# Norming the last stage's first chunk inside the scan, loading its weights raw, and moving a transform's butterflies to VectorE

### Which function is being tuned?

```python
# Mamba block
y = ssd_chunked(x, dt, A, Bs, Cs, D).reshape(b, l, D_INNER)
y = gated_rmsnorm(y, z, norm_w)          # y*silu(z), scaled by the row's rsqrt(mean square)
x = x + y @ W_out                        # W_out: 512 x 256
# gated MLP, last stage
xn = layernorm(x)                        # 2048 rows of 256
hidden = silu(xn @ W1.T) * (xn @ W3.T)   # W1, W3: 1024 x 256
x = x + fwht(hidden) @ W2.T              # W2: 256 x 1024; the kernel transforms W2 instead of hidden
```

### What was edited?

The last stage's first chunk is normed inside the scan's four draining steps: `rms` of its tiles, `mamba_out(0)`, the moments, the scaled rows and their transposes hang on those steps. The other chunks are scaled and normed between the steps of the MLP. W1 and W3 are loaded raw, in two halves of their columns, into a buffer of their own, and split by quarters by ScalarE and VectorE. The butterflies and the transform of W2 move from GpSimd and the first chunk to VectorE and the second chunk. Between the shared expert and the Mamba block, the first `xbc` product goes ahead of the last `down`, and the split of W_out goes behind the first convolution taps. Lines that are only "..." stand for parts left out.

```diff
             w2l = sb("w2l", [P, HT, DM], F32R, r)
             hh0 = sb("hh0", [P, HT, CH], F32R, r)
             hl0 = sb("hl0", [P, HT, CH], F32R, r)
+
+            def w1_raw_region(q):
+                return sb("w1_raw", [P, KT, 2, HID], F32, q)
+
+            w1_raw = region(w1_raw_region, 2 * KT * HID * 4)
+            w1l = sb("w1l", [P, KT, 2, HID], F32R, r)
             w1h = sb("w1h", [P, KT, 2, HID], F32R, r)
-            w1l = sb("w1l", [P, KT, 2, HID], F32R, r)
...
+            wv = [sb(f"wv{i}", [P, HT, DM], F32, r) for i in range(2)]
+            w2h = sb("w2h", [P, HT, DM], F32R, r)
+            hh, hl = zip((hh0, hl0), [sb(n, [P, HT, CH], F32R, r) for n in ("hh1", "hl1")])
+            h_act = [stage[i // 2][:, i % 2 * CH:(i % 2 + 1) * CH] for i in range(3)]
...
             mm, tr = nc.tensor.matmul, nc.tensor.transpose
-            pe.wait_ge(s_sadd, NT)
-            pe.wait_ge(s_sh, 3 * NC)
             wait_split(pe, W_OUT - 1)
...
             for c in range(NC):
                 pe.wait_ge(s_xTl, KT * (2 * NC + c + 1))
                 xbc(c, 0)
+                if c == 0:
+                    last_shared()
+                    pe.wait_ge(s_sadd, NT)
                 xbc(c, 1)
...
-            scan_loop(pe, ((3, pe_yT), (4, pe_project), (0, pe_segments), (1, pe_sums)))
+            scan_loop(pe, ((3, pe_yT), (4, pe_project), (0, pe_segments), (1, pe_sums)), {NT + 2: mlp_rows_T})
+
+        def mlp_rows_T(pe):
+            pe.wait_ge(s_ya, 3 * NT)
+            pe.wait_ge(s_S, NB + NT)
+            pe_norm(pe, 3 * NC)
...
-            wait_split(act, W_OUT)
             for c in range(NC):
                 raw(c, 0)
                 if c:
                     silu(c - 1, CONV_TILES - 1)
                 raw(c, 1)
+                if c == 0:
+                    split_high(act, W_OUT)
...
                 raw(c, 4)
+                if c == 0:
+                    wait_split(act, W_OUT)
...
-                      {NT + 1: mlp_weights_first, NT + 2: rms_sqrt})
-            for n in range(LOADS_C + 2, LOADS_D):
-                split_high(act, n)
-
-        def mlp_weights_first(act):
-            act.wait_ge(s_xw, NT)
-            act.wait_ge(s_xdt, NT)
-            act.wait_ge(s_xD, NT)
-            for n in range(LOADS_C, LOADS_C + 2):
-                split_high(act, n)
-
-        def rms_sqrt(act):
+                      {NT: rms_first_sqrt, NT + 1: mlp_first_sqrt, NT + 2: mlp_first_high})
+
+        def w1_quarter(q):
+            return (slice(None), slice(None), slice(None), slice(q * HID // 4, (q + 1) * HID // 4))
+
+        def w1_high(act, q):
+            act.wait_ge(s_w1ld[q // 2], 32)
+            nc.scalar.activation(w1h[w1_quarter(q)], w1_raw[w1_quarter(q)], ACT.Copy).then_inc(s_w1h, 1)
+
+        def w1_low(dve, q):
+            dve.wait_ge(s_w1h, q + 1)
+            part = w1_quarter(q)
+            nc.vector.tensor_tensor(w1l[part], w1_raw[part], w1h[part].bitcast(F32), ALU.subtract).then_inc(s_w1l, 1)
+
+        def rms_first_sqrt(act):
             act.wait_ge(s_rms, 1)
-            nc.scalar.activation(rms[:, 1, :], rms[:, 0, :], ACT.Sqrt).then_inc(s_rmss, 1)
+            nc.scalar.activation(rms[:, 1, 0:TPC], rms[:, 0, 0:TPC], ACT.Sqrt).then_inc(s_rmss, 1)
+
+        def mlp_first_sqrt(act):
+            norm_sqrt(act, 3 * NC)
+            for q in (0, 1):
+                w1_high(act, q)
+
+        def mlp_first_high(act):
+            act.wait_ge(s_rms, 3)
+            nc.scalar.activation(rms[:, 1, TPC:], rms[:, 0, TPC:], ACT.Sqrt).then_inc(s_rmss, 1)
+            norm_high(act, 3 * NC)
+            w1_high(act, 2)
 
         def act_copies(act, j, b):
...
+                        if c + q == 0 and k == TAPS - 1:
+                            split_low(dve, v, W_OUT)
...
             dve.wait_ge(s_wst, 1)
-            scan_loop(dve, ((1, dve_mix), (2, dve_sums), (3, dve_yT), (2, dve_skip), (0, dve_weigh), (2, dve_gate), (0, dve_mask)))
-
+            scan_loop(dve, ((1, dve_mix), (2, dve_sums), (3, dve_yT), (2, dve_skip), (0, dve_weigh), (2, dve_gate), (0, dve_mask)),
+                      {NT: mlp_first_rows, NT + 1: mlp_first_scale, NT + 2: mlp_first_low})
+
+        FIRST_DONE = NB * (TPC - 1) + 1
+
+        def mlp_first_rows(dve):
+            v = nc.vector
+            dve.wait_ge(s_sq, FIRST_DONE)
+            v.tensor_scalar(rms[:, 0, 0:TPC], ssq[:, 0:TPC], 1.0 / DI, EPS, ALU.mult, ALU.add).then_inc(s_rms, 1)
+            dve.wait_ge(s_rmss, 1)
+            v.reciprocal(rms[:, 2, 0:TPC], rms[:, 1, 0:TPC]).then_inc(s_rms, 1)
+            dve.wait_ge(s_rms, 2)
+            dve.wait_ge(s_po, FIRST_DONE)
+            mamba_out(0)
+            dve.wait_ge(s_x3, TPC)
+            norm_moments(dve, 3 * NC)
+
+        def mlp_first_scale(dve):
+            norm_scale(dve, 3 * NC)
+            w1_low(dve, 0)
+
+        def mlp_first_low(dve):
+            v = nc.vector
             dve.wait_ge(s_sq, NT)
-            v.tensor_scalar(rms[:, 0, :], ssq[:], 1.0 / DI, EPS, ALU.mult, ALU.add).then_inc(s_rms, 1)
-            dve.wait_ge(s_rmss, 1)
-            v.reciprocal(rms[:, 2, :], rms[:, 1, :]).then_inc(s_rms, 1)
-            dve.wait_ge(s_rms, 2)
+            v.tensor_scalar(rms[:, 0, TPC:], ssq[:, TPC:], 1.0 / DI, EPS, ALU.mult, ALU.add).then_inc(s_rms, 1)
+            w1_low(dve, 1)
+            dve_rest(dve, 3 * NC)
+            dve.wait_ge(s_rmss, 2)
+            v.reciprocal(rms[:, 2, TPC:], rms[:, 1, TPC:]).then_inc(s_rms, 1)
+            dve.wait_ge(s_rms, 4)
             dve.wait_ge(s_po, NT)
...
         def mlp_pe(pe):
             mm = nc.tensor.matmul
-            pe_norm(pe, 3 * NC)
-            wait_split(pe, LOADS_D - 1)
...
                 c, m = n // HT, n % HT
                 need(pe, s_hm, n - 1)
+                if c == 0 and m % 2 == 0:
+                    pe.wait_ge(s_w1l, m // 2 + 1)
                 w = slice(m * P, (m + 1) * P)
...
                     last.then_inc(s_hdn, 1)
+                    if i == 1 and c + 2 < NC:
+                        pe_norm(pe, 3 * NC + c + 2)
 
             for c in range(NC):
                 pe.wait_ge(s_xTl, KT * (3 * NC + c + 1))
                 for m in range(HT):
                     up(HT * c + m)
-                    if c == 0 and m >= HT - 1 - W2_PARTS and m < HT - 1:
+                    if c == 1 and HT - 1 - W2_PARTS <= m < HT - 1:
                         transform(m - (HT - 1 - W2_PARTS))
-                    if c + 1 < NC and m == HT - 3:
-                        pe_norm(pe, 3 * NC + c + 1)
+                    if c == 0 and m == HT - 2:
+                        pe_norm(pe, 3 * NC + 1)
                 if c:
                     down(c - 1)
             down(NC - 1)
 
+        OUT_AT = (HT + 3, 2 * HT + 2)
+        SQRT_AT = (4, HT + 5, 2 * HT + 4)
         W2_PARTS = HT * DM // CH
         w2_bank = lambda i: banks[4 + i % 2]
...
             silu(0)
+            w1_high(act, 3)
             for n in range(1, HT * NC):
-                for f, i in ((silu, n), (high, n - 1))[::-1 if n % HT == 0 else 1]:
-                    f(i)
-                if HT - W2_PARTS <= n < HT:
-                    transformed_high(n - (HT - W2_PARTS))
-                if n % HT == HT - 2 and n // HT + 1 < NC:
-                    norm_high(act, 3 * NC + n // HT + 1)
+                c, m = n // HT, n % HT
+                if m == 0:
+                    high(n - 1)
+                    if c >= 2:
+                        norm_high(act, 3 * NC + c)
+                    silu(n)
+                else:
+                    silu(n)
+                    high(n - 1)
+                if n == HT - 1:
+                    norm_high(act, 3 * NC + 1)
+                if c == 1 and m >= HT - W2_PARTS:
+                    transformed_high(m - (HT - W2_PARTS))
+                if n in SQRT_AT:
+                    norm_sqrt(act, 3 * NC + c + 1)
             high(HT * NC - 1)
 
         def mlp_dve(dve):
             v = nc.vector
 
             first = 3 * NC
-            mamba_out(0)
-            dve.wait_ge(s_x3, TPC)
-            norm_moments(dve, first)
-            mamba_out(1)
-            norm_scale(dve, first)
-            for c in range(2, NC):
-                mamba_out(c)
-            dve_rest(dve, first)
-            dve.wait_ge(s_x3, NT)
-            for c in range(1, NC):
-                norm_moments(dve, first + c)
 
             def transformed_low(i):
                 dve.wait_ge(s_w2h, i + 1)
+                if i == 0:
+                    dve.wait_ge(s_op, NT)
...
-            def add_out(c):
-                for i in range(TPC):
+            def add_out(c, lo=0, hi=TPC):
+                for i in range(lo, hi):
                     t = c * TPC + i
                     dve.wait_ge(s_hdn, t + 1)
                     v.tensor_tensor(X[:, t, :], X[:, t, :], banks[4 + t % 2][:, 0:DM], ALU.add).then_inc(s_out, 1)
 
+            def butterfly(i):
+                step = 1 << i
```

(116 more changed lines are left out.)

### What does the profiler show before the change?

One profiled execution on the slowest core, in us unless ns is written; L12 is line 12 of the kernel. 1 busy time (PEld: TensorE's weight loads), 2 busy tenths in 40 slices (PEclk: granted clock), 3 DMA queues, 4 the chain that ended last, 5 costly groups with the idle time before them and its releaser, 6 DMA issues. The chain is left out here.

```text
span 697.7 us, 9749 instructions
## 1 busy us (share of the span) xinstructions
PE 563.2 (81%) x3095; PEld 450.4 (65%) x3096; DVE 473.0 (68%) x934; ACT 291.4 (42%) x634; POOL 232.1 (33%) x182
## 2 busy tenths in 40 slices
PE   2721766999999987888976799999961798999997
PEld 1720345788887866666764366777640576989897
DVE  6999988544443555987866699999969744534341
ACT  2542341444544434577666244444441243323220
POOL 1075104433330540531000888888639100000000
PEclk9965787999999999899999899999985699999999
DMA  8200600333332310211001000000110000000001
GB/s 317 78 1 30 175 1 30 107 92 104 99 96 96 131 54 8 61 31 31 1 0 45 16 0 2 0 0 0 60 60 0 1 0 1 1 31 0 31 1 61
DMA packets 22640, 32.39 MB, mean 46 GB/s; under 512 B 3856, under 2 KB 18672, under 8 KB 22608
## 3 DMA queue, kind: packets, MB, share of 16 engines
q1 hardware_dynamic: 13584, 17.55, 7.5%
q0 software_dynamic: 3408, 9.31, 4.8%
q10 hardware_dynamic: 5616, 5.11, 2.1%
HBM read 22.66 MB, written 9.31 MB: 46 GB/s over the span
## 5 line engine op out<-in xcount | busy, mean ns | idle before, releaser
L1133 POOL DMA_INDIRECT gx<-normed_rows,row_i x39 | 39.4, 1010 | 95.3 <-PE bank L1799 52.4
L1687 PE MATMUL bank<-K,xhat 128*128 128x128 f32 x128 | 25.1, 334 | 54.9 <-DVE xhat L1377 54.9
L397 PE MATMUL bank<-xTh,w1h 128*128 128x512 f32 x128 | 53.5, 418 | 15.6 <-DVE xTl L1399 15.6
L1141 POOL DMA_INDIRECT xs<-slots_out,slot_i x32 | 36.9, 1152 | 74.1 <-DVE X L729 43.2
L994 DVE TENSOR_TENSOR h_act<-h_act,bank 128x512 f32<-128x512 f32 x32 | 22.0, 688 | 54.3 <-ACT h_act L954 54.3
L1687 PEld LDWEIGHTS bank<-K,xhat 128*128 128x128 f32 x128 | 18.2, 164 | 61.7 <-issue 52.9
L703 POOL TENSOR_TENSOR R<-K,dts 128x1024 f32<-128x1024 f32 x16 | 31.2, 1947 | 67.5 <-DVE dts L819 67.5
L954 ACT ACTIVATE h_act<-bank 128x512 f32<-128x512 f32 x32 | 19.1, 598 | 78.8 <-PE bank L399 78.8
L398 PE MATMUL bank<-xTl,w1h 128*128 128x512 f32 x128 | 51.8, 404 | 0.0
L399 PE MATMUL bank<-xTh,w1l 128*128 128x512 f32 x128 | 51.5, 402 | 0.0
L752 DVE SCALAR_TENSOR_TENSOR cv<-xin,cw,cv 128x512 f32<-128x512 f32 x48 | 35.6, 744 | 15.0 <-ACT cv L577 14.9
(11 more groups left out here) (281 smaller groups left out, 1840.3 us busy)
## 6 DMA issues: line engine op xcount, KB each, us to landing
slots_out<-yo ACTq DMA_DIRECT2D x39, 128.0 KB, 1.7
gul<-in_w_gu_t SPq DMA_DIRECT2D x4, 704.0 KB, 9.3
X<-in_x SPq DMA_DIRECT2D x4, 512.0 KB, 5.8
normed_rows<-xhat SPq DMA_DIRECT2D x4, 512.0 KB, 3.6
stage<-in_w_t SPq DMA_DIRECT2D x4, 512.0 KB, 3.4
out<-X SPq DMA_DIRECT2D x4, 512.0 KB, 2.9
stage<-in_w_in SPq DMA_DIRECT2D x2, 644.0 KB, 5.4
d1l<-in_w_down_t SPq DMA_DIRECT2D x2, 512.0 KB, 6.0
```

Source lines behind the costliest of these rows:

```text
L397: nc.tensor.matmul(o, ah, bh, start=first, stop=False)
L1133: g.indirect_dma_start(gx[j % 4][:], None, xn_dram, bass.IndirectOffsetOnAxis(row_i[:, j:j + 1], 0)).then_inc(s_gx[j % 4], 16)
L1141: g.indirect_dma_start(got[t % 4][:, k, :], None, ys_dram, bass.IndirectOffsetOnAxis(slot_i[:, k, t:t + 1], 0)).then_inc(s_got[t % 4], 16)
L1687: last = nc.tensor.transpose(norm_bank(n, k)[:, i * P:(i + 1) * P], xhat[:, c * TPC + i, k * P:(k + 1) * P], ident)
```

### How fast was the old version?

| | |
|---|---|
| time, median of 3 runs | 702.33 us (701.91 to 702.37) |
| the profiled execution's own time | 699.69 us |
| span of its profile | 697.7 us |
| busy: PE / PEld / DVE | 563.2 / 450.4 / 473.0 us |
| busy: ACT / POOL | 291.4 / 232.1 us |
| mean granted clock of TensorE | 0.917 of full speed |

### Faster or slower?

Faster: a run takes 2.7% less time than it did.

| | before | after |
|---|---|---|
| time, median | 702.35 us | 683.49 us |
| ratio, 95% interval | | 0.9729 [0.9713, 0.9746] |
| the profiled execution's own time / its span | 699.69 / 697.7 us | 683.19 / 681.4 us |
| busy: PE / DVE | 563.2 / 473.0 us | 563.1 / 467.7 us |
| busy: ACT / POOL | 291.4 / 232.1 us | 298.7 / 206.1 us |

A forecast was written before the change was run, and what follows sets the result against it. The prediction took TensorE's wait for VectorE between the scan and the MLP as the bound where the change acts. It summed 702.3 - 20 - 2.5 - 2 + 3 to about 681 us, between 675 and 688.

The forecast's parts named there:

- The wait before the MLP, forecast to give 20 us: Between the scan's last matmul and the MLP's first useful one: gap of 27.4 us shrinks to about 7, 20 gained.
- the eight slow ones: Between scan and MLP: eight VectorE additions take 11.90 us while GpSimd subtracts; four without it took 1.67.
- The slip of the scan, 2 to 4 us, and 2 us of waiting after it: Draining steps: about 5 us of VectorE work against 2.16 idle delays scan's end 2 to 4; TensorE then waits perhaps 2.
- 2.5 us for the clock at the MLP's start: MLP's start: TensorE began at half clock; with a short gap about 2.5 us of that goes.
- 3 us given back in the MLP: First two MLP chunks: VectorE's added additions, moments and butterflies, with ScalarE's table loads, cost 3 us.
- VectorE's 4 us in a butterfly step against TensorE's 2.8: First two MLP chunks: three butterfly steps take VectorE 4 us each against about 2.8 of TensorE.
- 2 us at the shared expert's end: Shared expert's end: the next stage's first product fills TensorE's wait of 2.79 us, about 2 us gained.

### Why was the prediction right, and which of its terms were not?

The time, 683.49 us, lies 2.5 above the 681 that was forecast and inside the range of 675 to 688; two terms of the sum failed, and the errors partly cancelled. The main cause of the gain is that VectorE's additions, which TensorE waits for between the scan and the MLP, no longer run beside GpSimd's work. With nothing but GpSimd's subtractions and butterflies cut out of the kernel before, and VectorE's work left as it was, the time fell from about 702 to 686.57 us, ratio 0.9787 [0.9759, 0.9816], where the whole change gave 0.9729 [0.9713, 0.9746]. Sixteen additions of 128x256 then took 6.6 us, not 18.8. The stretch from GpSimd's last `R` in the scan to the first MLP matmul, called the wait before the MLP here, shrank by 16.8 us, 15.1 of them after the point where GpSimd's work begins.

- **The wait before the MLP, forecast to give 20 us, gave 24.6.** The prediction saw that the additions were slow beside GpSimd, and did not make that a term of its own; it took GpSimd to be subtracting beside the eight slow ones, where its low parts were done at 526.67 us and the butterflies of W2 ran, additions and subtractions in turn. Going back from the changed kernel step by step shows the shares: norming the first chunk after the drain costs 5.7 us, adding the other three chunks 4.2, GpSimd's butterflies beside them 8.5. The last 6.2 to the kernel before are what still differs, GpSimd's low parts of W1 and W3 among it, and were not measured by themselves. So 9.9 us are the order of the work where GpSimd is idle, and 14.7 the rest, close to the 15.1 of the run that cut GpSimd's work. The two cannot simply be added, for both take slow additions off the path: with the butterflies on GpSimd in both kernels, the new order shortened the wait by 15.5 us (49.3 to 33.8) and the time from 695.59 to 680.43 us.
- **The slip of the scan, 2 to 4 us, and 2 us of waiting after it.** From GpSimd's last `R` to the last projection the kernel before takes 26.9 us (490.12 to 517.06) and the changed one 28.4 (489.92 to 518.33), a slip of 1.5; the wait after it is 0.76. Both were sized too high. With the first chunk normed behind the drain and not inside it, the kernel took 692.66 us.
- **2.5 us for the clock at the MLP's start.** TensorE does start the MLP at full clock, 1.00 in the stretch from 520 to 525 us where the kernel before had 0.50 from 545 to 550. What this alone was worth was not measured.
- **3 us given back in the MLP: this term failed, by size.** With the clock term the MLP should have grown by about half a microsecond; it grew by 8.5, from 152.1 to 160.6, and by 4.3, to 156.4, in the profile of the kernel with only the square root moved back, whose MLP has the same instructions. The prediction weighed VectorE's 4 us in a butterfly step against TensorE's 2.8 and counted the surplus. What holds TensorE up is work that it needs at one point: it waits 2.3 us for the last butterfly and 2.6 for the last low part of W2 before the first down projection, both new, and 1.1 for the second chunk's rows, beside 3.2 for the low parts of the second chunk, which was 3.8 before. Waits of 3.8 us became 9.3 in the one profile and 9.4 in the other, and that part stands. In the changed kernel's profile each of the three larger ones was followed by a stretch below full clock (0.50 to 0.66 in windows of 5 us); in the other profile only the 3.2 us were (0.73). The rest is this clock: TensorE was busy in the MLP for 144.4 us before, and for 147.3 and 143.1 in these two. With the butterflies on GpSimd and all else as changed, the MLP took 157.1 us, inside that spread, and the kernel 680.43.
- **2 us at the shared expert's end: this term gave nothing, and another edit gave 3.2.** The first product of the Mamba block ahead of the last down projection did bring the first convolution tap forward, from 278.27 to 275.83 us, in profiles whose last low part of the shared expert stands at 267.61 and 267.56. But the split of W_out, now behind the first taps, waits there, and by the fourth tap the two kernels are level, at 282.66 and 282.64. VectorE in the kernel after:

```profile
275.83 0.75 DVE L766 SCALAR_TENSOR_TENSOR cv<-xin,cw,cv 128x512 f32<-128x512 f32 x1
...
281.50 1.23 DVE L380 TENSOR_TENSOR wol<-stage,woh 128x1024 fp32r<-128x1024 f32 x1 [1.19 <-ACT woh L373]
282.64 0.75 DVE L766 SCALAR_TENSOR_TENSOR cv<-xin,cw,cv 128x512 f32<-128x512 f32 x1
```

What did shorten this stretch, from the experts' end to the last tap, by 3.2 us, is an edit that the prediction did not speak of and the diff above leaves out: the square root of the Mamba block's first norm, and the scaling behind it, come one step later in the shared expert's pipeline. ScalarE in the kernel before:

```profile
250.45 1.28 ACT L1181 ACT_TABLE_LOAD   x1
254.64 0.21 ACT L1181 ACTIVATE std<-var 128x4 f32<-128x4 f32 x1 [2.91 <-DVE var L1364]
254.86 1.28 ACT L1261 ACT_TABLE_LOAD   x1
```

It sat 2.91 us between two table loads, waiting for a variance, while the next silu, and behind it TensorE for 2.60 us, waited in turn. With that edit alone undone the stretch was 3.3 us longer, 150.0 us, where the kernel before took 149.9; the kernel's time, 683.57 us, did not show it. That the sum came out near the 2 us forecast was luck.

Against the forecast the profiles show 4.6 us more gained before the MLP, 8.0 more lost in it, 1.2 more gained at the shared expert's end, and 3.0 lost at the start, where nothing was changed. That makes 5.2 us less gain than forecast; by the medians, for which the profiled execution of the kernel before was 2.7 us fast, it is 2.5. A hit this close is in part luck.

### What carries over to other kernels?

When VectorE is what TensorE waits for, look first at what GpSimd does in the same microseconds: four of the same additions in 1.67 us at one place of a trace and in 5.24 at another are the sign, and giving GpSimd's part another place or another engine can be worth as much as a new order of the work (here 14.7 us and 9.9 of the wait, and the two overlap). When work is moved from a gap into a pipelined stage, do not compare loads by the step only; ask at which instruction the moved result is needed, since that wait comes whole. A square root between two table loads belongs where its input is already there.

### What did the runs show of the hardware?

VectorE's operations were not slowed alike by GpSimd. Slowed were additions with two tensors in SBUF (0.48 us each, and 1.24 in the mean of sixteen of which twelve ran beside it), a scaling of four tiles (1.38 to 2.74), a subtraction of 1,024 columns (1.22 to 1.75), and even a `rms` scaling of 16 columns, which took 2.35 us beside GpSimd's subtraction and 0.17 without it. Those that read one operand from PSUM were not (0.68 for `yTl`, 1.27 for two `xTl`, beside it or alone), nor were the statistics of four tiles (1.40). The loss can fall on GpSimd too: in the kernel with all four chunks in the gap and the butterflies on GpSimd, one such subtraction took 1.21 us at 517.11, and GpSimd's subtraction of 256 columns, begun 0.03 us later, took 1.78 where others took 0.72. The Trainium skill, SBUF — State Buffer, "Who interferes with whom", says that VectorE and GpSimd share one pair of ports, that a VectorE instruction with two inputs in SBUF contends with a GpSimd instruction that reads SBUF, that `tensor_scalar` can contend as well, and that one with at most one input there otherwise does not; the slowed and the unslowed operations named here agree with it.

The clock answered the same waits differently in two executions. The changed kernel and the one with the square root put back run the same MLP, with the same waits of 3.2, 2.6 and 2.3 to 2.4 us; in the one the mean granted clock over it was 0.96 and TensorE busy for 147.28 us, in the other 0.98 and 143.14:

```profile
521.00:681.00 160.00, 147.28 (x800) 126.31 (x799) 77.11 (x152) 51.49 (x85) 0.00 (x0) 0.96 0.04 14
```

```profile
524.00:680.00 156.00, 143.14 (x800) 123.13 (x800) 77.10 (x153) 51.70 (x86) 0.00 (x0) 0.98 0.04 14
```

The Trainium skill, TensorE: Matmul & The Clock Gate, Part 1, says that where the clock changes depends on the phase of the unit that watches TensorE, and varies from run to run; these two profiles agree. A spread of 4 us in one stage is enough to hide an effect of 3 us in the time of four runs, which showed in its own stage.
